# Two graph layers on 8 cores: product groups with one wait per operand, the first weights in two parts, and new orders of work

### Which function is being tuned?

```python
# layer 0, for each of 16 graphs: x [512, 256], adj [512, 512]
Xw = x @ Wv + bv
e = leaky_relu((Xw @ aw[:d, 0])[None, :] + (Xw @ aw[d:, 0])[:, None] + ab[0], 0.2)
T = adj * exp(e);  T = T / (T.sum(-1, keepdims=True) + 1e-12)
H = x @ Wk[0] + bk[0] + (T @ x) @ Wk[1] + bk[1] + (T @ T @ x) @ Wk[2] + bk[2]
x1 = layernorm(x + relu(H))
# layer 1: two hypergraph convolutions with I = (adj != 0), degrees dn and be
conv(z, W, b) = dn * (I @ (be * (I.T @ (z @ W.T)))) + b
y = conv(layernorm(relu(conv(x1, W1, b1))) * gamma + beta, W2, b2) + x1
out = layernorm(x1 + y)
```

### Which lines change?

The first graph's pieces on TensorE become groups over all four blocks: one wait for each operand, and then the matmuls of the group. Waits that an earlier step of the same engine has already passed are left out in many other steps too. The 256 KB of Wk[1] come in two loads of 128 KB, and are split into high and low parts load by load. The first low parts are made ahead of the vector columns, and TensorE takes its first projections ahead of and between the small steps on the vectors. The lists of all engines are reordered, the rest of the kernel included; the diff shows the start of TensorE's and VectorE's lists, and one swap among the hops. No computation is added or taken away.

```diff
-            def load_wb(half):
-                sp.dma_start(wb_raw[half], Wk[1 - half].rearrange("(p k) c -> p k c", k=DB)
-                             ).then_inc(wb_loaded[half], DMA)
+            def load_first_wb(k):
+                sp.dma_start(wb_raw[0][:, k, :], Wk[1].rearrange("(p k) c -> p k c", k=DB)[:, k, :]
+                             ).then_inc(wb_loaded[k], DMA)
+
+            def load_wb():
+                sp.dma_start(wb_raw[1], Wk[0].rearrange("(p k) c -> p k c", k=DB)).then_inc(wb_loaded[2], DMA)
...
-            def project_first_hi(half, k, r):
-                pe.wait_ge(wb_hi_done[half], 1)
+            def project_first_hi(k):
+                pe.wait_ge(wb_hi_done[0], k + 1)
                 pe.wait_ge(xt_hi_done[0], k + 1)
-                product(bank[0][r][:, HALF[half]], [(at(xt_hi[0], k, r), wb_hi[:, k, HALF[half]])],
-                        start=False, stop=False)
-
-            def project_first_lo(half, k, r):
-                pe.wait_ge(wb_lo_done, half + 1)
+                for r in range(NB):
+                    product(bank[0][r][:, HALF[0]], [(at(xt_hi[0], k, r), wb_hi[:, k, HALF[0]])], start=False, stop=False)
+
+            def project_first_lo(k):
                 pe.wait_ge(xt_lo_done[0], k + 1)
-                product(bank[0][r][:, HALF[half]], [(at(xt_lo[0], k, r), wb_hi[:, k, HALF[half]]),
-                                                    (at(xt_hi[0], k, r), wb_lo[:, k, HALF[half]])],
-                        start=False, stop=False)
+                for r in range(NB):
+                    product(bank[0][r][:, HALF[0]], [(at(xt_lo[0], k, r), wb_hi[:, k, HALF[0]])], start=False, stop=False)
+                pe.wait_ge(wb_lo_done[0], k + 1)
+                for r in range(NB):
+                    product(bank[0][r][:, HALF[0]], [(at(xt_hi[0], k, r), wb_lo[:, k, HALF[0]])], start=False, stop=False)
 
             def hop_bias(g, r, stop):
+                return nc.tensor.matmul(bank[g][r][:, D:2 * D], bk_ones[:, :], bk_split[:, :], start=False, stop=stop)
+
+            def first_biases():
                 pe.wait_ge(constants_done, 2)
                 pe.wait_ge(bk_split_done, 2)
-                return nc.tensor.matmul(bank[g][r][:, D:2 * D], bk_ones[:, :], bk_split[:, :], start=False, stop=stop)
-
-            def first_bias(r):
-                hop_bias(0, r, False)
+                for r in range(NB):
+                    hop_bias(0, r, False)
...
-            def wait_score_weights():
-                pe.wait_ge(score_w_hi_done, 1)
-                pe.wait_ge(score_w_lo_done, 1)
-
-            def first_y2(k, r):
-                pe.wait_ge(wa_hi_done, 1)
-                pe.wait_ge(wa_lo_done, 1)
+            def first_y2(k):
+                if k == 0:
+                    pe.wait_ge(wa_split, 2)
+                    pe.wait_ge(score_w_split, 2)
+                    pe.wait_ge(vcols_done, 3)
                 pe.wait_ge(xt_hi_done[0], k + 1)
                 pe.wait_ge(xt_lo_done[0], k + 1)
-                wait_score_weights()
-                pe.wait_ge(vcols_done, 3)
-                last = product(bank_y2[r][:, 0:DA], three(at(xt_hi[0], k, r), at(xt_lo[0], k, r),
-                                                          wa_hi[:, k, :], wa_lo[:, k, :]),
-                               start=(k == 0), stop=(k == DB - 1))
-                if k == DB - 1:
-                    last.then_inc(y2_ps[0], 1)
+                for r in range(NB):
+                    last = product(bank_y2[r][:, 0:DA], three(at(xt_hi[0], k, r), at(xt_lo[0], k, r),
+                                                              wa_hi[:, k, :], wa_lo[:, k, :]),
+                                   start=(k == 0), stop=(k == DB - 1))
+                    if k == DB - 1:
+                        last.then_inc(y2_ps[0], 1)
...
+            project_first_hi(0)
             vector_columns()
-            project_first_hi(0, 0, 0)
-            project_first_hi(0, 0, 2)
-            project_first_hi(0, 0, 1)
-            project_first_hi(0, 0, 3)
+            project_first_lo(0)
             score_constant()
             score_weights()
-            project_first_lo(0, 0, 2)
-            project_first_lo(0, 0, 0)
-            project_first_lo(0, 0, 1)
-            project_first_lo(0, 0, 3)
-            project_first_hi(0, 1, 2)
-            project_first_hi(0, 1, 3)
-            first_y2(0, 0)
-            first_y2(0, 1)
-            first_y2(0, 2)
-            first_y2(1, 0)
-            first_y2(1, 1)
-            first_y2(0, 3)
-            project_first_hi(0, 1, 1)
-            first_y2(1, 2)
-            first_y2(1, 3)
-            project_first_lo(0, 1, 1)
-            project_first_lo(0, 1, 3)
-            project_first_lo(0, 1, 2)
-            project_first_hi(0, 1, 0)
-            first_bias(1)
-            project_first_lo(0, 1, 0)
+            project_first_hi(1)
+            project_first_lo(1)
+            first_y2(0)
+            first_y2(1)
+            first_biases()
             next_y2(0)
             transpose_si(0)
             next_y2(1)
-            first_bias(2)
+            project_second(0)
             next_y2(2)
-            first_bias(0)
             next_y2(3)
-            project_second(0)
             project_second(1)
+            project_second(2)
+            project_second(3)
+            transpose_si(1)
             project_next(0)
...
             hop_two(0, 0)
+            hop_two(0, 1)
             hop_one(1, 2)
-            hop_two(0, 1)
...
+            def first_wb_hi(k):
+                act.wait_ge(wb_loaded[k], DMA)
+                copy(wb_hi[:, k, HALF[0]], wb_raw[0][:, k, :], wb_hi_done[0])
...
+            def first_wb_lo(k):
+                dve.wait_ge(wb_hi_done[0], k + 1)
+                lo_of(wb_lo[:, k, HALF[0]], wb_raw[0][:, k, :], wb_hi[:, k, HALF[0]], wb_lo_done[0])
+
+            def wb_part_lo():
+                dve.wait_ge(wb_hi_done[1], 1)
+                lo_of(wb_lo[:, :, HALF[1]], wb_raw[1], wb_hi[:, :, HALF[1]], wb_lo_done[1])
...
             constants()
+            x_lo(0)
+            first_wb_lo(0)
             vector_columns()
-            wb_part_lo(0)
-            x_lo(0)
+            first_wb_lo(1)
+            x_lo(1)
             score_constant()
+            score_w_lo()
             wa_part_lo()
-            score_w_lo()
-            x_lo(1)
             next_x_lo(0)
+            next_x_lo(1)
             y2_part_lo(0, 0)
-            next_x_lo(1)
             bk_lo()
             y2_part_lo(0, 1)
             score_parts(0)
             y2_part_lo(0, 2)
             y2_part_lo(0, 3)
+            wb_part_lo()
```

More of the change, by code:

```diff
@@ L140, in gnn_resnorm @@
         xt_loaded = [[sem(f"xt_loaded{g}{k}") for k in range(DB)] for g in range(G)]
-        wb_loaded, wa_loaded = [sem(f"wb_loaded{half}") for half in range(2)], sem("wa_loaded")
+        wb_loaded, wa_loaded = [sem(f"wb_loaded{part}") for part in range(3)], sem("wa_loaded")
         stored, wvt_loaded, vec_loaded, bk_loaded, w1_loaded, rows_loaded, w2_loaded = (
@@ L149, in gnn_resnorm @@
             sem(n) for n in ("ident_done", "zeros_done", "bk_zero_done", "constants_done"))
-        vcols_done, score_ps, wa_hi_done, wa_lo_done, score_w_hi_done, score_w_lo_done = (
-            sem(n) for n in ("vcols_done", "score_ps", "wa_hi_done", "wa_lo_done", "score_w_hi_done", "score_w_lo_done"))
-        wb_hi_done, wb_lo_done = [sem(f"wb_hi_done{half}") for half in range(2)], sem("wb_lo_done")
+        vcols_done, score_ps, wa_split, score_w_split = (
+            sem(n) for n in ("vcols_done", "score_ps", "wa_split", "score_w_split"))
+        wb_hi_done, wb_lo_done = ([sem(f"wb_{s}_done{half}") for half in range(2)] for s in ("hi", "lo"))
         bk_split_done = sem("bk_split_done")
@@ L265, in store @@
                              y[g][:, first:last, :]).then_inc(stored, DMA)
-            load_wb(0)
+            load_first_wb(0)
+            load_first_wb(1)
             load_vec()
@@ L273, in _ @@
             load_next_xt(1)
-            load_wb(1)
+            load_wb()
             load_bk()
@@ L351, in project_second @@
             def project_second(r):
[L352 to L355, removed]
+                if r == 0:
+                    pe.wait_ge(wb_hi_done[1], 1)
+                    pe.wait_ge(wb_lo_done[1], 1)
+                    pe.wait_ge(xt_hi_done[0], DB)
+                    pe.wait_ge(xt_lo_done[0], DB)
                 product(bank[0][r][:, HALF[1]], [t for k in range(DB) for t in three(
@@ L362, in project_next @@
                     pe.wait_ge(score_cols[1], 2)
-                pe.wait_ge(wb_hi_done[0], 1)
-                pe.wait_ge(wb_hi_done[1], 1)
-                pe.wait_ge(wb_lo_done, 2)
+                    for half in range(2):
+                        pe.wait_ge(wb_hi_done[half], 1 if half else DB)
+                        pe.wait_ge(wb_lo_done[half], 1 if half else DB)
+                    pe.wait_ge(constants_done, 2)
```

(245 more changed lines are left out.)

12 lines of the change are left out of this document (removed).

### Where does the old version spend its time?

One profiled execution on the slowest core, in us unless ns is written; L12 is line 12 of the kernel. 1 busy time (PEld: TensorE's weight loads), 2 busy tenths in 40 slices (PEclk: granted clock), 3 DMA queues, 4 the chain that ended last, 5 costly groups with the idle time before them and its releaser, 6 DMA issues.

```text
span 122.0 us, 2876 instructions; the slowest of 8 cores (119.7 to 122.0 us)
## 1 busy us (share of the span) xinstructions
PE 112.4 (92%) x762; PEld 103.1 (85%) x762; DVE 94.5 (77%) x257; ACT 64.5 (53%) x141; POOL 27.3 (22%) x46
## 2 busy tenths in 40 slices
PE   3998799999999999999999999999999999999910
PEld 3767589988899899999988887888999999999900
DVE  2048163598999999899979999999999952869981
ACT  3520221798997630675997624754847352550450
POOL 3007300000000000215520000000200785996341
PEclk9999855999999999999999999999999999999997
DMA  2999999997007953700000000000000000000034
GB/s 81 192 281 262 345 260 276 116 113 280 5 0 127 341 220 61 290 1 0 5 0 3 0 3 0 0 5 0 0 0 0 5 5 0 5 0 0 33 139 172
DMA packets 7034, 11.06 MB, mean 91 GB/s; under 512 B 614, under 2 KB 2796, under 8 KB 7020
## 3 DMA queue, kind: packets, MB, share of 16 engines
q1 hardware_dynamic: 6732, 10.36, 31.1%
q10 hardware_dynamic: 288, 0.52, 2.1%
HBM read 9.84 MB, written 1.05 MB: 89 GB/s over the span
## 4 chain that ended last, share of the span: by engine, by line
PE 79%; DMA 5%; issue 4%; DVE 4%; ACT 3%; SPq 1%; POOL 1%; POOLq 1%; DVEq 0%; ACTq 0%
PE banks L300 73%; DMA xw<-L_gnn_Wk 5%; PE banks L312 4%; ACT x L734 1%; DVE stats L1079 1%; DVE xw L1145 1%; ACT x L740 1%; PE banks L346 1%; PE banks L419 1%; ACT two_hi L647 1%; POOL one_hi L1370 1%; POOLq L30 1%; DVE one_lo L912 1%; POOL wa_hi L1370 0%; DVE mean_var L1074 0%
## 5 line engine op out<-in xcount | busy, mean ns | idle before, releaser
L1399 POOL TENSOR_TENSOR rstd<-mean_var,minus_half 128x2 f32<-128x2 f32 x7 | 4.9, 695 | 35.1 <-DVE mean_var L1074 35.1
L647 ACT ACTIVATE one_hi<-xw 128x256 fp32r<-128x256 f32 x16 | 6.5, 414 | 9.0 <-DVE xw L1127 4.9
L1410 POOL TENSOR_SCALAR var_eps<-squares 128x2 f32<-128x2 f32 x4 | 1.3, 316 | 42.4 <-ACT x L734 42.4
L647 ACT ACTIVATE two_hi<-banks 128x256 fp32r<-128x256 f32 (+1 forms) x12 | 5.2, 455 | 10.4 <-PE banks L300 10.3
L912 DVE TENSOR_TENSOR two_lo<-banks,two_hi 128x256 fp32r<-128x256 f32 (+1 forms) x12 | 5.8, 508 | 5.3 <-ACT two_hi L647 4.9
L300 PE MATMUL banks<-two_hi,big_hi 128*128 128x258 f32 x32 | 9.2, 286 | 0.1
L300 PE MATMUL banks<-one_hi,big_hi 128*128 128x256 f32 x32 | 9.1, 284 | 0.0
L300 PE MATMUL banks<-w_hi,big_hi 128*128 128x256 f32 x32 | 9.1, 284 | 0.0
L300 PE MATMUL banks<-one_hi,big_lo 128*128 128x256 f32 x32 | 9.0, 282 | 0.0
L300 PE MATMUL banks<-one_lo,big_hi 128*128 128x256 f32 x32 | 9.0, 282 | 0.0
L300 PE MATMUL banks<-two_hi,big_lo 128*128 128x258 f32 x32 | 9.0, 281 | 0.0
(11 more groups left out here) (154 smaller groups left out, 398.7 us busy)
## 6 DMA issues: line engine op xcount, KB each, us to landing
adj_in<-adjt SPq DMA_DIRECT2D x4, 512.0 KB, 9.2
adj_in<-adj SPq DMA_DIRECT2D x2, 1024.0 KB, 6.8
x_in<-x SPq DMA_DIRECT2D x2, 512.0 KB, 13.0
xw<-L_gnn_Wk SPq DMA_DIRECT2D x3, 256.0 KB, 6.5
out<-xw SPq DMA_DIRECT2D x3, 256.0 KB, 2.1
attn<-xt ACTq DMA_DIRECT2D x2, 256.0 KB, 4.5
attn<-xt SPq DMA_DIRECT2D x2, 256.0 KB, 6.7
w_raw<-L_gnn_W SPq DMA_DIRECT2D x1, 512.0 KB, 13.4
```

What stands on the lines that cost most here:

```text
L647: nc.scalar.activation(dst, src, ACT.Copy, scale=scale).then_inc(signal, 1)
L1399: nc.gpsimd.tensor_tensor(rstd[n][g][:, b], mean_var[n][g][:, b, 1], minus_half[:, b], ALU.pow).then_inc(rstd_done[g], 1)
L1410: nc.gpsimd.tensor_scalar(var_eps[g][:, b], squares[g][:, b], 1.0 / D, EPS_LN, ALU.mult, ALU.add).then_inc(x1_shift_steps[g], 1)
```

### How fast was the old version?

| | before |
|---|---|
| time, median of 3 runs | 123.45 us (122.98 to 123.84) |
| the profiled execution's own time | 123.52 us |
| its span on the slowest core (core 4) | 122.0 us |
| spans of all cores | 119.7 to 122.0 us |
| PE busy | 112.4 us (92%) |
| DVE busy | 94.5 us (77%) |
| ACT busy | 64.5 us (53%) |
| POOL busy | 27.3 us (22%) |
| mean granted TensorE clock, core 4 and core 5 | 0.965 and 0.993 |
| chain that ended last | PE 79%, DMA 5%, issue 4%, DVE 4%, ACT 3% |

### Faster or slower?

New time over old: 0.9722, so faster.

| | before | after |
|---|---|---|
| time, median | 123.41 us (122.98 to 123.84, 4 runs) | 120.13 us (119.55 to 122.98, 4 runs) |
| ratio | | 0.9722, 95% interval 0.9677 to 0.9767 |
| the profiled execution's own time | 123.52 us | 119.55 us |
| span of the slowest core in it | 122.0 us | 118.0 us |
| spans of all cores | 119.7 to 122.0 us | 117.5 to 118.0 us |

The change saves 3.3 us. Executions that took over 1.5% longer than the fastest of the same kernel, or in which one die lay over 1% behind the other at a lower clock, count as slow and are left out of the ratios; a single core with a low clock can bring that about, as in the one of 122.98 us (mean clock of core 5 0.966).

The account below looks back on a forecast made before the run. The prediction took TensorE, busy for 92% of the span, to bound the kernel. It summed 123.45 - 3.4 (y2 issue) + 0.7 (evictions and score columns) = 120.75 us, predicting 120.8 us, range 119.0 to 122.9.

Parts of the forecast that it names:

- The main cause: First graph's y2 on TensorE: waiting once per operand removes nearly all the slow issue between eight pieces, about 3.4 us saved.
- What was given back: Second graph's y2: TensorE waits for ScalarE and VectorE to empty the banks and for score columns, 0.7 us lost.
- The step that failed: the clock: Whole kernel: the slowest core probably keeps a similar or larger loss to slow clock; core 4 ended 2.3 us behind.
- the split weights, the earlier low parts: TensorE from 7 us on: they keep it fed, but it was not waiting for their operands; counted as nothing.
- The later orders: Reorderings later in the kernel: they meet a TensorE without gaps, counted as zero.

Follow-up runs that it names:

- graded waits: The changed kernel with 1, 2, 3 passed waits ahead of pieces two to four of y2's first half, 4, 5, 6 in the second; 120.71 us.

### Why was the prediction right, and where it missed?

The forecast was 120.8 us with a range of 119.0 to 122.9; the kernel takes 120.13 us, down from 123.41.

- **The main cause was named.** The main cause of the gain is that TensorE no longer passes seven waits, all long fulfilled, ahead of every three-matmul piece of the first graph's y2. A piece took 0.79 us and takes 0.36 us. With the hoisting of these waits as the only edit to the old kernel, cores that kept the full clock went from 120.75 to 118.3 us (medians of spans), and the time from 123.22 to 121.70 us; with the waits put back into the changed kernel, full-clock cores went from 117.9 to 121.25 us, and the time to 124.95 us. That the gaps were the engine's own issuing could be read from their label, "issue". Their length understates the cost: ahead of the second to the sixth piece on core 5 of before only 0.16 to 0.20 us of idle time show, while each piece starts 0.43 us later (0.79 against 0.36 us) than without the waits.
- **Its size was near, partly by luck.** The forecast was 3.4 us saved for eight pieces less 0.7 us given back, 2.7 us net; full-clock cores gained 120.75 - 117.9 = 2.85 us. But the first piece keeps its waits, so seven gaps close, worth 3.0 us, and hoisting alone measured 120.75 - 118.3 = 2.45 us. The other 0.4 us comes from the rest of the change, which the forecast counted as nothing.
- **What was given back stands at another place.** The forecast put it ahead of the second graph's y2, on emptying the y2 banks and on the score columns. The chain of the changed kernel shows TensorE standing 0.52 us before the biases instead, for the low part of the hop biases, which VectorE makes behind the first emptied block. The emptying is on that path, the score columns are not. Another 0.29 us of issue stand at 23.36 us, before the second graph's projections, whose first piece waits for eight semaphores.
- **The step that failed: the clock.** The forecast expected the slowest core to keep "a similar or larger loss" to the clock, and counted nothing for the split weights, the earlier low parts and the new start. Its first half is true where only the waits go: 22 of 32 cores dropped (their mean clock was below 0.982, which in the profiles goes with a stretch at a granted clock of 0.50), and in the profile the slowest ended 3.1 us behind the fastest (120.9 against 117.8 us), with 1.69 us of standing for a load in it. But in the whole change none of 32 cores dropped in the executions behind the ratio, and 4 of 48 over all six executions. With the old sequence of the first steps put back into the changed kernel, and nothing else, 13 of 24 cores dropped (19 of 32 over all executions) and the time was 122.32 us, against 123.53 us of the kernel before beside it. So drawing the first projections ahead of and between the small vector products is worth 1.6 us (121.70 to 120.13) to 2.2 us (122.32 to 120.13) of the slowest core, through the clock and through the time that TensorE stands for the load of Wv; the two were not separated. It needs the hoisted waits: with the new start and the waits put back, 18 of 48 cores dropped (36 of 72 over all executions). The forecast counted it as zero on the ground that TensorE did not wait for those operands. In the rows of before it did, 0.60 us for a low part of x on core 4 and 0.46 us for the high part of Wk[1] on core 7, though the first piece of y2 starts no earlier than it did (10.76 to 12.21 us before, 11.51 to 12.36 us after, over the cores); and the profile's rows of granted clock showed that most cores were not at full clock.
- **The two errors offset, which is luck.** The sum started from the slowest core's time and subtracted a full-clock gain; with the waits alone that was 0.9 us too good (121.70 against 120.8), and with the clock kept it was 0.7 us too cautious.
- **The later orders were rightly counted as zero.** From hop one to the end of the span it is 88.1 us after and 87.7 us before, and with the old later lists the changed kernel took 120.19 us. Loading Wk[1] in one transfer again gave 120.22 us, so the 128 KB parts bring nothing measurable either.
- **Not settled.** What exactly lets the clock fall. In the profiles of all these kernels, six cores stood 0.80 us or more for a load before 12 us, and all six dropped. Others dropped without such a stand: core 0 of the kernel before was busy without a pause from 7.0 to 9.8 us, but with transposes of 3 columns and products of 1 and 2 columns, and core 4 of the kernel before, its slowest, dropped (0.50 from 14.5 to 21 us) among pieces of y2 with gaps between them.

### What carries over to other kernels?

When a chain of TensorE work shows small "issue" gaps at a regular pace, count the waits ahead of each piece: seven fulfilled waits per three matmuls took the piece from 0.36 to 0.79 us, and one edit that lets a group wait once took 1.5 us off a kernel of 123 us. Then look at the granted clock of every core, not only of the slowest: here the old order of the start, with tiny products early and a load that TensorE came to too early, took 122.32 us against 120.13. Work that is ready anyway, placed ahead of and between such steps, took that back, but only once the gaps were gone too. With the gaps closed a clock drop was dearer here (1.1 us between the medians of dropped and full-clock cores with only the waits hoisted, 0.5 us before), so the two are judged together.

### What did the runs show of the hardware beyond what was expected?

- Fulfilled waits aren't priced one by one. With graded waits (core 1, full clock), a piece with 1 to 5 of them started 0.35 to 0.37 us after the one before it (0.44 us behind the first piece), and one with 6 after 0.52 us. With the waits put back (core 0, full clock), pieces with 7 started 0.76 to 0.84 us after the one before, or 0.93 us behind the piece with 9; 12 left TensorE idle for 0.99 us ahead of the first piece.
- Which cores dropped changed between executions of the same kernel, and how many did changed with the kernel: over all executions 64 of 96 cores before, 22 of 32 with only the waits hoisted, 36 of 72 with only the waits put back into the changed kernel, 19 of 32 with only the old start put back, and 4 of 48 after the change. With graded waits added to the changed kernel, the one of eight cores that dropped (mean clock 0.980, span 119.2 us) was also the slowest; it had stood 1.26 us for the load of Wv.
- The price of a drop differs from kernel to kernel: 121.25 against 120.75 us in the kernel before, 119.4 against 118.3 us with the waits hoisted, 122.5 against 121.25 us with the waits put back into the changed kernel. Gaps hide part of it: on cores 0, 2 and 3 of before pieces with seven waits start 0.76 to 0.79 us apart at either clock (on core 7, at half clock, 0.64 and 0.65 us). But the third kernel has the gaps too, so they are not the whole account.
